# A graph layer with a small FFN: the second FFN product from f16 parts turned by a DMA, and another order of ScalarE's work in a step

## The edit

- The weighted hidden values are kept in one tile `hall` of 288 columns, split into f16 high and low parts by ACT and DVE, turned by one DMA transpose (five blocks of 128 columns), and multiplied in f16: seven matmuls for each half of the output. The three TensorE transposes of a step go. The product moves behind the first FFN product of the step, ahead of `mix` part 7. A factor s_h * s_2 is taken out again by `o_inv` as the result is added to x.
- w2 and w_out are no longer prepared by TensorE ahead of pass 1 (six jobs and eleven loads go); their loads, scale, split and four DMA transposes are spread over pass 1 (steps 0 to 26), on DVE, GpSimd and the DMA queue of SyncE.
- ACT in a step of pass 2: q's exponentials come first, ahead of the normalised n and its high part; the high part of y comes behind that of a.
- DVE: the low part of the hidden values is made behind that of n, ahead of the q work.

```diff
+    HK = (NEXP + 1) * HID
+    FFN_PARTS = ((0, 0), (0, 2), (1, 1), (1, 3), (2, 4), (3, 5), (4, 6))
+    FFN_LAST = 3 * HID
...
-        w2_hi = sb("w2_hi", [P, NGRP, D], F32R)
-        w2_lo = sb("w2_lo", [P, NGRP, D], F32R)
-        wo3 = sb("wo3", [3 * HID, D], F32R)
-        hwT_hi = sb("hwT_hi", [P, NGRP, P], F32R)
-        hwT_lo = sb("hwT_lo", [P, NGRP, P], F32R)
-        sh3T = sb("sh3T", [3 * HID, P], F32R)
+        wf = sb("wf", [P, 7, D], F16)
+        hT = sb("hT", [P, 5, P], F16)
+        hst = sb("hst", [P, 5 * P], F16)
+        hall = sb("hall", [P, HK + HID])
+        hs = hall[:, NEXP * HID:]
...
-        JOBS = ([("w", c, h) for c in range(C) for h in range(2)] + [("fin", c, 0) for c in range(C)]
-                + [("wo", 0, h) for h in range(2)] + [("w2", g, h) for g in range(NGRP) for h in range(2)])
+        JOBS = ([("w", c, h) for c in range(C) for h in range(2)] + [("fin", c, 0) for c in range(C)])
...
-            for k in range(3):
-                sp.dma_start(wout3[:, :, k * HID:(k + 1) * HID],
-                             w_out.rearrange("(n p) h -> p n h", p=P)).then_inc(ffn_loaded, 16)
-            for e in range(NEXP):
-                sp.dma_start(w2rows[:, :, e, :], w2[e].rearrange("(n p) h -> p n h", p=P)).then_inc(ffn_loaded, 16)
...
+                if t.base <= NEXP:
+                    e = t.base
+                    sp.wait_ge(job_done, 2 * C)
+                    sp.dma_start(w2cat[:, :, e * HID:(e + 1) * HID],
+                                 (w2[e] if e < NEXP else w_out).rearrange("(n p) h -> p n h", p=P)).then_inc(w2_loaded, 16)
+                if t.base - W2_FROM - 5 in W2_TURNS:
+                    k = W2_TURNS.index(t.base - W2_FROM - 5)
+                    r = slice(2 * k, min(2 * k + 2, 7))
+                    sp.wait_ge(w2_staged, k + 1)
+                    sp.dma_start_transpose(wf[:, r, :].rearrange("p r (n m) -> p (r n) m", m=P),
+                                           staging[k % 3][:, 0:(r.stop - r.start) * D]).then_inc(wf_loaded, 16)
                 if t.i is None and 0 <= t.base - P1_LAST < WO_LOADS:
...
+                if o.within(NT):
+                    wait(sp, ffn_done, count_of(o - 1, 2, 2))
+                    sp.wait_ge(h_lo, count_of(o, 1, 1))
+                    sp.dma_start_transpose(hT[:, :, :], hst[:, :]).then_inc(hT_loaded, 16)
                 if f.within(NT):
...
+                    return staging[i % 3][:, j * D:(j + 1) * D].rearrange("p (n m) -> p n m", m=P)
+
+                w, third = w2cat, HK // 3
+                if k < 3:
+                    pool.wait_ge(w2_dve, W2_SCALE)
+                    cut = w[:, :, k * third:(k + 1) * third]
+                    pool.tensor_scalar(cut, cut, s_2, None, ALU.mult).then_inc(w2_scaled, 1)
+                elif k == 3:
+                    pool.wait_ge(w2_scaled, 3)
+                    pool.wait_ge(e_index, E_INDEXED)
+                    pool.tensor_copy(area(0, 0), w[:, :, 0:P])
+                elif k == 4:
+                    pool.tensor_copy(area(0, 1), w[:, :, P:2 * P]).then_inc(w2_staged, 1)
+                elif k == 5:
+                    pool.wait_ge(w2_staged, 1)
+                    pool.tensor_tensor(area(1, 0), w[:, :, 0:P], area(0, 0), ALU.subtract)
+                elif k == 6:
+                    pool.tensor_tensor(area(1, 1), w[:, :, P:2 * P], area(0, 1), ALU.subtract).then_inc(w2_staged, 1)
+                elif k == 7:
+                    pool.tensor_copy(area(2, 0)[:, :, 0:HID], w[:, :, 2 * P:HK])
+                elif k == 8:
+                    pool.tensor_copy(area(2, 0)[:, :, HID:P], w[:, :, 0:P - HID])
+                elif k == 9:
+                    pool.tensor_copy(area(2, 1), w[:, :, P - HID:2 * P - HID]).then_inc(w2_staged, 1)
+                else:
+                    a = area(3, 0)
+                    pool.wait_ge(wf_loaded, 16)
+                    pool.memset(a[:, :, 3 * HID:], 0.0)
+                    pool.tensor_copy(a[:, :, 0:2 * HID], w[:, :, 2 * P - HID:HK]).then_inc(w2_hi, 1)
+                    pool.wait_ge(w2_hi, 1)
+                    pool.tensor_tensor(a[:, :, 2 * HID:3 * HID], w[:, :, 2 * P:HK], a[:, :, HID:2 * HID],
+                                       ALU.subtract).then_inc(w2_staged, 1)
+
...
+                act.activation(e, e, ACT.Copy, bias=-1.0).then_inc(qexp_done, 1)
+
             act.wait_ge(mid_pe, 3)
             act.wait_ge(mid_dve, MID_ALL)
             act.wait_ge(mv_kept, NT)
+            act.wait_ge(wf_loaded, 16 * 4)
 
             def step(t):
                 n, f, p, o = t + 1, t + 2, t - 1, t - 2
+                if n.within(NT):
+                    wait(act, a_lo, count_of(t, 2, 2))
+                    elu(n, 0)
+                    elu(n, 1)
                 if p.within(NT):
                     act.wait_ge(rstd2_ready, count_of(p, 2, 2))
...
                     act.activation(ns[:, 0, :], xn2[:, :], ACT.Copy, scale=LN_SCALE).then_inc(n_hi, 1)
-                if n.within(NT):
-                    wait(act, a_lo, count_of(t, 2, 2))
-                    for h in range(2):
-
-                        act.wait_ge(q_done, count_of(n, 2, h + 1))
-                        e = phi[:, h * HALF:(h + 1) * HALF]
-                        act.activation(e, bank(2 + h), ACT.Relu, scale=q_ninv).then_inc(q_chain, 1)
-                        act.wait_ge(q_chain, count_of(n, 4, 2 * h + 1))
-                        act.activation(e, e, ACT.Exp, scale=-1.0).then_inc(q_chain, 1)
-                        act.wait_ge(q_chain, count_of(n, 4, 2 * h + 2))
-                        act.activation(e, e, ACT.Copy, bias=-1.0).then_inc(qexp_done, 1)
                 if o.within(NT):
-                    act.wait_ge(h_turned, count_of(o, 1, 1))
-                    wait(act, ffn_done, count_of(t - 3, 2, 2))
-                    act.activation(hwT_hi[:, :, :].rearrange("p c n -> p (c n)"), ps[:, 0, 0:2 * P], ACT.Copy)\
+                    act.wait_ge(gate_chain, count_of(o, GATE_N, GATE_N))
+                    wait(act, hT_loaded, count_of(o, 16, 0))
+                    act.activation(hst[:, 0:HK], hall[:, 0:HK], ACT.Copy, scale=s_h).then_inc(h_hi, 1)
+                    act.activation(hst[:, 2 * HK:2 * HK + HID], hall[:, NEXP * HID:HK], ACT.Copy, scale=s_h)\
                        .then_inc(h_hi, 1)
-                    act.activation(sh3T[:, :], ps[0:3 * HID, 0, 2 * P:3 * P], ACT.Copy).then_inc(h_hi, 1)
                 if f.within(NT):
                     normalise(f)
                     act.wait_ge(xn_ready, count_of(f, 1, 1))
                     wait(act, xT_loaded, count_of(f, 16, 0))
                     act.activation(xs[:, 0, :], xn[:, :], ACT.Copy, scale=LN_SCALE).then_inc(x_hi, 1)
-                    act.wait_ge(y_ready, count_of(f, 1, 1))
-                    wait(act, yT_loaded[n.slot], n.turn * 16 + 16)
-                    act.activation(ys[:, 0, :], gin, ACT.Copy, scale=s_y).then_inc(y_hi, 1)
                 if n.within(NT):
                     act.wait_ge(a_ready, count_of(n, 1, 1))
                     wait(act, aT_loaded[t.slot], t.turn * 16 + 16)
                     act.activation(as_[:, 0, :].rearrange("p (c i d) -> p i c d", i=2, d=DH),
                                    phi[:, :].rearrange("p (i c d) -> p i c d", i=2, d=DH), ACT.Copy, scale=s_a)\
                         .then_inc(a_hi, 1)
+                if f.within(NT):
+                    act.wait_ge(y_ready, count_of(f, 1, 1))
+                    wait(act, yT_loaded[n.slot], n.turn * 16 + 16)
+                    act.activation(ys[:, 0, :], gin, ACT.Copy, scale=s_y).then_inc(y_hi, 1)
                 if p.within(NT):
                     act.wait_ge(gate_chain, count_of(p, GATE_N, GATE_EXP))
...
-                    for g in range(NGRP):
-                        pe.transpose(ps[:, 0, g * P:(g + 1) * P],
-                                     hw[:, g * EPG:(g + 1) * EPG, :].rearrange("p e h -> p (e h)"), ident[:, :])
-                    pe.matmul(ps[0:3 * HID, 0, 2 * P:3 * P], sh3[:, :].bitcast(F32), ident[:, :],
-                              start=True, stop=True).then_inc(h_turned, 1)
                 if now:
-                    mix(t, 3)
...
-                    for h in range(2):
-                        cols = slice(h * HALF, (h + 1) * HALF)
-                        for g in range(NGRP):
-                            thrice(bank(6 + h), hwT_hi[:, g, :], hwT_lo[:, g, :], w2_hi[:, g, cols],
-                                   w2_lo[:, g, cols], g == 0, False)
-                        pe.matmul(bank(6 + h), sh3T[:, :], wo3[:, cols], start=False, stop=True)\
-                          .then_inc(ffn_done, 1)
-                if now:
-                    mix(t, 5)
+                    for k in range(3, 7):
+                        mix(t, k)
                 if post:
                     pe.wait_ge(nT_loaded, count_of(p, 16, 16))
                     for c in range(C):
```

(134 more changed lines are left out.)

9 lines of the change are left out of this document (1 added, 8 removed).

## What the kernel has to compute

```python
xn = layernorm(x)
x = x + gnn(xn, edges, W, b) + mix(xn, Wq, Wk, Wv, Wo)      # mix: linear attention, phi(q) = elu(q) + 1
flat = layernorm(x)
shared = swiglu(flat @ w_in.T) @ w_out.T                    # 1024 -> 64 -> 32 -> 1024
w_se = top-2 of (softmax over the experts of the chosen group) * probability of that group
h = swiglu(flat @ w1.T)                                     # [nodes, 32]
routed = sum over e of (h * w_se[:, e:e+1]) @ w2[e].T       # 8 experts x 32 hidden -> 1024
out = x + shared + routed
```

## Where the time went without the edit

| what | value |
|---|---|
| time, median of 3 runs | 2747.89 us (2744.71 to 2749.3) |
| the profiled execution: its time, and its span | 2746.81 us, 2745.1 us |
| busy share of the span: PE, DVE, ACT, POOL | 96%, 83%, 45%, 14% |
| TensorE in the chain that ended last | 89% of the span |
| distance of two steps of pass 2 (the starts of the same DVE row at 1959.42 and 1986.29 us) | 26.87 us |
| FFN matmul 128x512 in fp32r: mean of one (lines 953, 954, 955, 999) | 413, 392, 392, 396 ns |
| mix matmul 128x512 in f16: mean of one | 379 to 380 ns |
| ACT, q's exponentials of one half: Relu, Exp, Copy (lines 726, 728, 730) | 669, 630, 630 ns |
| DMA engines' busy share in pass 2 (602 to 2745 us) | 0.59 |

### One profiled run, no edit

The page is one execution under the profiler, slowest core; times in us unless marked ns, Lnnn a source line. Parts: engine busy times, 40 slices in busy tenths (PEclk is TensorE's granted clock), DMA queues, the critical chain, the costliest instruction groups (busy, mean ns, idle before and its releaser), DMA issues.

```text
span 2745.1 us, 47754 instructions
## 1 busy us (share of the span) xinstructions
PE 2634.8 (96%) x18429; PEld 1602.4 (58%) x18429; DVE 2278.0 (83%) x5106; ACT 1242.1 (45%) x1742; POOL 387.6 (14%) x595
## 2 busy tenths in 40 slices
PE   5799999869999999999999999999999999999996
PEld 4698999835555555555555555555555555555554
DVE  6677788658888888888888888888888888888884
ACT  1477777644343443434343443434343443434341
POOL 2124444101010101011010101011010101011010
PEclk9799999979999999999999999999999999999998
DMA  9886566435656565665656566665657566666641
GB/s 294 323 310 169 156 169 168 140 79 137 142 128 154 122 149 129 147 134 136 143 127 154 122 149 126 150 135 135 146 124 154 122 149 129 146 131 139 147 94 47
DMA packets 736730, 408.56 MB, mean 149 GB/s; under 512 B 678702, under 2 KB 678702, under 8 KB 736376
## 3 DMA queue, kind: packets, MB, share of 16 engines
q1 hardware_dynamic: 720072, 342.59, 53.0%
q10 hardware_dynamic: 10672, 41.94, 3.8%
q0 software_dynamic: 5760, 20.97, 3.7%
HBM read 146.38 MB, written 93.39 MB: 87 GB/s over the span
## 4 chain that ended last, share of the span: by engine, by line
PE 89%; DVE 6%; ACT 2%; issue 1%; POOL 1%; DMA 1%; ACTq 0%; SPq 0%; DVEq 0%; POOLq 0%
PE ps L944 20%; PE ps L947 19%; PE ps L946 19%; PE ps L953 4%; PE ps L954 4%; PE ps L955 4%; PE ps L883 3%; PE ps L862 3%; PE ps L973 2%; PE ps L856 2%; PE ps L999 1%; DVE stats L1111 1%; PE ps L892 1%; PE ps L983 1%; PE ps L985 1%
## 5 line engine op out<-in xcount | busy, mean ns | idle before, releaser
L944 PE MATMUL ps<-w_hi,zreg 128*128 128x512 f16 x1264 | 482.4, 382 | 0.9 <-DMA zreg<-greg 0.9
L947 PE MATMUL ps<-w_hi,zreg 128*128 128x512 f16 x1264 | 480.6, 380 | 0.0
L946 PE MATMUL ps<-w_lo,zreg 128*128 128x512 f16 x1264 | 480.6, 380 | 0.0
L947 PE MATMUL ps<-mreg,zreg 128*128 128x512 f16 x1264 | 479.1, 379 | 0.0
L946 PE MATMUL ps<-mreg,zreg 128*128 128x512 f16 x1264 | 479.1, 379 | 0.0
L944 PE MATMUL ps<-mreg,zreg 128*128 128x512 f16 x1264 | 479.0, 379 | 0.0
L744 ACT ACTIVATE greg<-greg,sc 128x1024 f16<-128x1024 f32 x79 | 90.7, 1149 | 436.1 <-DVE greg L1401 436.1
L584 POOL TENSOR_TENSOR phi<-phi,z 128x1024 f32<-128x1024 f32 x79 | 151.2, 1914 | 856.3 <-DVE z L1390 856.3
L715 ACT ACTIVATE xn<-zreg,mv 128x1024 f32<-128x1024 f32 x79 | 98.0, 1241 | 333.2 <-POOL mv L580 333.2
L753 ACT ACTIVATE exb<-exb 128x73 f32<-128x73 f32 x79 | 21.0, 266 | 477.2 <-DVE exb L1318 477.2
L944 PEld LDWEIGHTS ps<-w_hi,zreg 128*128 128x128 f16 x1264 | 123.7, 98 | 157.2 <-issue 22.0
(11 more groups left out here) (276 smaller groups left out, 5576.7 us busy)
## 6 DMA issues: line engine op xcount, KB each, us to landing
xreg<-in_x_dram SPq DMA_DIRECT2D x156, 512.0 KB, 4.0
greg<-agg_rows SPq DMA_DIRECT2D x78, 512.0 KB, 5.0
out_dram<-zreg SPq DMA_DIRECT2D x78, 512.0 KB, 3.5
agg_rows<-zreg ACTq DMA_DIRECT2D x10, 2048.0 KB, 16.1
agg_rows<-zreg ACTq DMA_DIRECT2D x16, 1024.0 KB, 5.4
zreg<-in_L_gnn_W_dram SPq DMA_DIRECT2D x1, 4096.0 KB, 14.6
agg_rows<-zreg ACTq DMA_DIRECT2D x1, 4096.0 KB, 13.5
zreg<-in_L_mix_Wo_dram SPq DMA_DIRECT2D x2, 1536.0 KB, 7.6
```

The costliest lines, as they stand in the source:

```text
L944: pe.matmul(bank(4 + h), lhs[:, c, :], u_hi[:, c, cols], start=(quarter == 0 and c == 0), stop=False)
L946: pe.matmul(bank(4 + h), lhs[:, c, :], u_lo[:, c, cols], start=False, stop=False)
L947: mm = pe.matmul(bank(4 + h), lhs[:, C + c, :], u_hi[:, c, cols], start=False, stop=(quarter == 3 and c == C - 1))
```

## Timing with the edit

New time over old: 0.9819, so faster.

| | before | changed |
|---|---|---|
| time, median of 4 runs | 2748.15 us (2744.71 to 2749.3) | 2697.69 us (2696.77 to 2699.45) |
| ratio to the kernel before, 95% interval | | 0.9819 (0.9802 to 0.9836) |
| span of the profiled execution | 2745.1 us | 2696.3 us |
| distance of two steps of pass 2 | 26.87 us | 26.12 us |

A forecast was written before the change was run, and what follows sets the result against it. TensorE was taken to bound pass 2: 0.55 to 0.75 us less in each of 79 steps, 43 to 59 us, plus 8 us of preparation, less 3 us in pass 1, gave 2694 us, 8 times in 10 between 2672 and 2730.

The forecast's parts named there:

- TensorE is the limit of pass 2: Pass 2: TensorE, busy 2120.8 of 2143 us, sets the step and was expected to stay the limit after the change.
- The transposes, 0.43 us a step: Pass 2, ahead of the mix matmuls: without TensorE's three transposes 0.43 us of each step go.
- The f16 product, 0.1 to 0.3 us a step: Pass 2, second FFN product: 14 matmuls shrink from 3.15 to 3.02 us; with late mix starts, up to 0.3 us goes.
- DVE's chain stays off the path: Pass 2: DVE's work comes 1 to 2 us later, but some 2 us of slack a step absorb it.
- the later wait for a's high part: Pass 2, DVE: a wait of 1.1 us a step that was to go with the change.
- The rival: Pass 2: DVE's lag makes TensorE wait over 1 us a step for x's transpose, 2790 us; slower in all 0.11.
- pass 1 gets GpSimd and DVE work that costs perhaps 3 us: Pass 1: the weight work moved onto GpSimd and DVE was to cost perhaps 3 us in all.
- The preparation: Ahead of pass 1: six jobs of four matmuls and their copies go, an estimated gain of 8 us.

## Looking back

### Why the prediction was right, and where its terms were off

Forecast: 2694 us, between 2672 and 2730, since TensorE sets the step of pass 2 and loses two pieces of its work. Measured: 2697.69 us, against 2748.15 us before.

**The main cause of the outcome:** TensorE's order in pass 2 got 0.73 us a step shorter (56.7 us over 78 steps). 0.42 of it is the transposes that left, and 0.28 the product's f16 operands; each was measured by a run of its own, as told below. The other 0.03 was not taken apart.

**TensorE is the limit of pass 2: right.** It was busy 2120.8 of 2143 us before and 2066.45 of 2094 us after, and putting the three transposes back into the changed kernel added 33.7 us (2731.34 us). If something else had set the step, they would have been hidden.

**The transposes, 0.43 us a step: right.** Put back, they hold up the mix matmuls by 0.43 us, and the 78 steps from the first to the last q take 33.1 us more, 0.42 each.

**The f16 product, 0.1 to 0.3 us a step: inside the range, but not for the reason given.** With f16 operands alone, the kernel before took 2722.24 us, 24 us less, or 0.28 us a step. Its fourteen matmuls take 3.03 us in f16, 0.216 each, and took 3.34 in fp32r, with starts 0.23 to 0.24 apart in most places. The forecast read only 0.1 us off the trace, by a miscount: between the starts at 1972.45 and 1976.67 us lie four distances of the mix's own matmuls and not five, which leaves 3.36 us for the fourteen. It went up to 0.3 on the ground that the mix matmuls behind start late. They hardly do: in the kernel before one distance there is 0.23 us and the next are 0.21 and 0.22. The two slips nearly cancel, and that is luck. The weight loads change with the type: an fp32r load of 128x128 took 188 ns, an f16 one 98. The Trainium skill, "TensorE: Matmul & The Clock Gate", section "Weight-path perf modes — Fast Weight Load (FWL) and DoubleRow", says that the fast load is on for 128 weights of a type other than fp32. With fp32r (which the profile prints as f32) taken as fp32, the loads of this case agree, 98 ns in f16 against 188. Whether the load or the matmul itself stretches the distance was not taken apart here.

**DVE's chain stays off the path: right, for the reason given, but the room is smaller than I took it for.** The forecast had DVE's low part of n come 1.9 us later; against the start of q it came 2.0 us later (7.2 us behind it, and 5.2 before). DVE waited 1.7 us for n's high part, and TensorE didn't wait. The forecast had the later wait for a's high part go, and it did. What it didn't see is how much hangs on ScalarE's new order. With the old order in the changed kernel the time was 2838.24 us, and with the exponentials alone moved back it was 2749.17 us. There DVE's own round is the step: 23.4 us busy, 1.2 us of gaps, and 2.3 us (with the whole old order 3.4 us) of waits for ScalarE work that starts from DVE's own results, with no wait of DVE for TensorE. My reading, which these traces fit and no run tests by itself, is that such a wait doesn't shrink as DVE falls behind TensorE. The new order doesn't pay alone either: in the kernel before, by itself, it made the time 2863.55 us, as TensorE then waited 1.4 us a step ahead of the FFN product, which stood earlier in the step.

**The rival** (TensorE waits for x's transpose, 2790 us) didn't come about: 2.9 us were to spare. With ScalarE's old order in the changed kernel TensorE did wait for that transpose, 1.4 us a step; its input comes from DVE, whose round was then the longer one.

**The step that missed: "pass 1 gets GpSimd and DVE work that costs perhaps 3 us".** It cost 14.6 us (413.0 to 427.6). The preparation gave 10.8 us where I had estimated 8, so the two together are a loss of 4 us in place of a gain of 5. The forecast gave no reason for its 3 us. GpSimd was busy for only 14% of the span, so the added operations look as if they could run in idle time. But in pass 1 a few rows of GpSimd and DVE are in the round of every step. The one step that holds DVE's maximum over the weights (2.54 us) is 2.15 us longer, and the steps with the staging's scaling and with a weight transpose ahead of a load of x are 5.1 and 4.6 us longer. Cutting GpSimd's staging to one column gave 2.7 us back at the first of those two and nothing at the other. How the rest splits between DVE's work, the transposes and the loads behind them was read from the traces and not tested by a run. By the whole time the cut gave 8 us, by the spans 4, and pass 1 of kernels with the same code in it differed by up to 4 us, so no more is claimed for it.

That the forecast still lay within 4 us of the time is in part luck. Pass 2 gave 56.7 us, 5.7 more than the middle of the forecast's 43 to 59, and the preparation and pass 1 came out 9 us worse than forecast. The stretches between the passes and behind the last q, which the forecast left out, took 1.7 and 2.4 us more in these two traces.

### What to carry to other kernels

- Where one engine is busy all through a stage, read the price of its work as the distance of starts around it, and multiply by the steps. Count the distances one by one: one too many hid two thirds of the f16 gain here. Read rightly the trace gives 0.43 and about 0.3 us, and single changes measured 0.42 and 0.28.
- Before an operand is made by another chain, ask for each wait on that chain what its start is tied to. In the traces here a wait on work tied to the limiting engine's result (1.7 us a step in the changed kernel) cost nothing, and waits on work tied to the waiting engine's own results (2.3 and 3.4 us) were added to its round every time. Two reorderings that look harmless cost 4.3% of the kernel before (the new order alone) and 5.2% of the changed kernel (the old order put back). In the first the late work was what TensorE's next product needed, and there a wait tied to TensorE's own q was no longer free; only in the second is it the waits added to DVE's round.
- Work moved out of a serial preparation into a pipelined pass isn't free because the engine's busy share is low: look at what stands behind it in that engine's order and in the DMA queue, in that one step.

### What the runs showed of the hardware

- An fp32r matmul 128x512 starts 0.23 to 0.24 us after the one before it and an f16 one 0.216, both at a granted clock of 1.00 (700 to 2500 us); weight loads take 188 and 98 ns.
- A DMA transpose of 128x640 f16 values landed in a median of 3.1 us in the changed kernel and one of 128x2048 in 4.4 to 5.0 us. With the fifth one in a step the DMA engines' busy share in pass 2 was 0.65 where it was 0.59, without a wait on TensorE. The median from issue to landing of the loads of agg was 6.1 to 6.6 us in the kernels with five and 5.0 to 5.6 in those with four.
- A copy over 128x288 from SBUF to f16 took ScalarE 0.52 us, and GpSimd's scaling of 128x768 in f32 2.21 us where its copy of 128x1024 to f16 took 1.04.
